# An expert feed-forward kernel: VectorE reads the expert numbers of four blocks at every fourth block

## The diff under test

Each call of `copy_weights` loaded its own expert number. Now the call of every fourth block (U = 4) loads the numbers of this block and the three after it into four registers, one after the other, and the other three calls load nothing. Where the four reach into the blocks that are planned later (NA = 33 and up), VectorE first waits for that part of the plan.

```diff
+            experts = {}
+
             def copy_weights(t):
                 if within(t, 0):
-                    e = dve.value_load(block_e[0:1, t:t + 1], min_val=0, max_val=E - 1)
+                    if t % U == 0:
+                        if t + U > NA:
+                            dve.wait_ge(s["blocks"], 2)
+                        for n in range(t, min(t + U, NB)):
+                            experts[n] = dve.value_load(block_e[0:1, n:n + 1], min_val=0, max_val=E - 1)
+                    e = experts[t]
                     reused(dve, "hid", t, WR)
                     reused(dve, "y", t, WR)
                     dve.tensor_copy(ws[:, t % WR:t % WR + 1, :], w1x[:, bass.ds(e, 1), :]).then_inc(s["w1_copy"], 1)
```

## The program it belongs to

```python
h = tok_embedding(x)                       # 32 x 128 tokens, D = 128, masked table rows
h = h + attention(layernorm(h))            # 8 heads, latent q and kv, rope, causal
h = h + ffn(layernorm(h))                  # the part that the change touches

def ffn(x):                                # E = 8 experts, K = 2 per token, hidden size 512
    h = layernorm(x) * ln_g + ln_b
    topk_vals, topk_idx = top_k(h @ w_r.T + b_r, 2)
    gates = softmax(topk_vals)
    hid = gelu(h @ W1[e] + b1[e])          # for the two experts e of each token
    y = hid @ W2[e] + b2[e]
    return x + sum_k gates[k] * y[topk_idx[k]]
```

## Baseline

| what | value |
|---|---|
| time, median of 3 | 534.28 us |
| profiled execution, its own time | 530.82 us |
| its span | 529.0 us |
| TensorE matmul busy | 409.9 us (77%), 2854 instructions |
| VectorE busy | 408.9 us (77%), 1664 instructions |
| ScalarE busy | 366.4 us (69%) |
| GpSimd busy | 306.6 us (58%) |
| 375 to 395 us: TensorE, VectorE, GpSimd busy | 19.23, 16.34, 15.50 of 20 us |
| 412 to 430 us | 18.00, 11.22, 12.81 of 18 us |
| 450 to 475 us | 25.00, 15.10, 12.64 of 25 us |
| 490 to 508 us | 17.11, 12.69, 8.73 of 18 us |
| granted TensorE clock from 375 to 518 us | 1.00 |

### Its profile

One profiled execution on the slowest core, in us unless ns is written; L12 is line 12 of the kernel. 1 busy time (PEld: TensorE's weight loads), 2 busy tenths in 40 slices (PEclk: granted clock), 3 DMA queues, 4 the chain that ended last, 5 costly groups with the idle time before them and its releaser, 6 DMA issues. The chain is left out here.

```text
span 529.0 us, 12766 instructions
## 1 busy us (share of the span) xinstructions
PE 409.9 (77%) x2854; PEld 299.5 (57%) x2884; DVE 408.9 (77%) x1664; ACT 366.4 (69%) x1362; POOL 306.6 (58%) x344
## 2 busy tenths in 40 slices
PE   3237878787787787788788688856998999999970
PEld 1114544544444444455455355444987999999960
DVE  3445998999999999999999999854784665667753
ACT  0114888788788788788887788864665777777751
POOL 5774665666666656656556456551777754545531
PEclk9968999999999999999999999997999999999996
DMA  5930000000000000000000000200233233244553
GB/s 135 313 74 22 7 17 11 12 11 11 12 11 12 21 26 16 21 23 11 22 12 20 13 11 17 58 16 27 70 79 81 90 93 84 72 137 146 162 170 96
DMA packets 35450, 29.67 MB, mean 56 GB/s; under 512 B 9336, under 2 KB 30656, under 8 KB 35376
## 3 DMA queue, kind: packets, MB, share of 16 engines
q1 hardware_dynamic: 27680, 17.74, 12.7%
q0 software_dynamic: 6368, 11.04, 6.5%
q10 hardware_dynamic: 1328, 0.06, 0.2%
HBM read 16.81 MB, written 12.01 MB: 54 GB/s over the span
## 5 line engine op out<-in xcount | busy, mean ns | idle before, releaser
L450 POOL DMA_INDIRECT slots_y<-ysb,y_idx x71 | 71.0, 1000 | 65.9 <-DVE ysb L1354 59.6
L877 ACT ACTIVATE hid_b<-pj,ws 128x128 f32<-128x128 f32 x284 | 81.0, 368 | 40.4 <-PE pj L713 40.4
L713 PE MATMUL pj<-xsT_b,ws 128*128 128x128 f32 x568 | 78.5, 282 | 6.8 <-issue 5.4
L713 PEld LDWEIGHTS pj<-xsT_b,ws 128*128 128x128 f32 x568 | 70.6, 195 | 9.7 <-issue 7.8
L376 POOL DMA_INDIRECT listed_x<-hn_all,pos_all x64 | 64.9, 1014 | 16.5 <-issue 14.9
L768 ACT ACTIVATE prob<-sc,nmax,norm_w 128x128 f32<-128x128 f32 x128 | 56.9, 462 | 10.3 <-DVE nmax L1035 10.3
L1338 DVE COPY ws<-w1x 128x644 f32 x71 | 36.8, 519 | 34.3 <-DVE ysb L1354 33.4
L610 PE MATMUL pt<-pT_b,vt 128*64 128x512 f32 x128 | 35.1, 620 | 31.2 <-ACT pT_b L852 31.2
L393 POOL TENSOR_TENSOR qh<-qh,norm_w 128x128 f32<-128x128 f32 x32 | 12.8, 401 | 62.6 <-DVE norm_w L1134 62.5
L408 POOL TENSOR_TENSOR probn<-prob,linv 128x512 f32<-128x512 f32 x32 | 33.3, 1040 | 25.5 <-DVE linv L1197 25.4
L846 ACT ACTIVATE pT_b<-pt,norm_w 128x512 f32<-128x512 f32 x32 | 22.0, 687 | 35.5 <-PE pt L675 35.5
(11 more groups left out here) (225 smaller groups left out, 1136.6 us busy)
## 6 DMA issues: line engine op xcount, KB each, us to landing
xs<-listed_x SPq DMA_DIRECT2D x71, 65.0 KB
y<-slots_y SPq DMA_DIRECT2D x32, 128.0 KB, 2.3
w1x<-in_L_ffn_W SPq DMA_DIRECT2D x1, 2048.0 KB, 10.1
out<-res_all SPq DMA_DIRECT2D x32, 64.0 KB
slots_y<-ysb,y_idx POOLq DMA_INDIRECT x71, 2.5
listed_x<-hn_all,pos_all POOLq DMA_INDIRECT x64, 2.3
listed_x<-spare SPq DMA_DIRECT2D x15, 65.0 KB
uval_all<-in_L_tok_mask_u,words_T POOLq DMA_INDIRECT x32, 2.4
```

The lines of the kernel that those rows point to most:

```text
L450: pool.indirect_dma_start(slots_y, bass.IndirectOffsetOnAxis(ap=y_idx[:, n % OR:n % OR + 1], axis=0), ysb[:, n % OR, :], None).then_inc(y_ ...
L713: last = pe.matmul(pj[:, b * 512 + c * P:b * 512 + (c + 1) * P], ws[:, n % WR, c * P:(c + 1) * P], xsT[:, b, :], start=True, stop=True)
L877: last = act.activation(hid[:, b, c, :], pj[:, b * 512 + c * P:b * 512 + (c + 1) * P], ACT.Gelu, bias=ws[:, w, C_B1 + c:C_B1 + c + 1])
```

## On the chip

Run time went up by 3.4%.

The kernel takes 552.50 us with the change (median of 4 runs, 551.81 to 553.05) against 534.08 us before (median of 4, 533.26 to 534.95): 18.4 us slower, ratio 1.0344 with a 95% interval of 1.0321 to 1.0367. The forecast was 546.5 us, 539 to 552 us: the direction is right, the time lies 0.5 us above the range, and the loss is 18.4 us where 12 us were forecast. The two profiled executions lie further apart than the medians, 551.96 and 530.82 us (spans 550.1 and 529.0 us), so a sum read from the two traces has to come to 21.1 us.

The account below looks back on a forecast made before the run. TensorE was taken to bound the block loop from about 407 to 475 us. Losses of 10 us (packed), 2.5 us (mixing) and 1 us or less (start), less 1.5 us, made 12 us slower: 546.5 us, range 539 to 552.

Parts of the forecast that it names:

- Direction: Whole kernel: slower, by 12 us; chance of slower by over 0.2% 0.90.
- The rival: Register loads: the four fetches overlap, three more cost only some tenths of a us, about 531 us; chance of faster 0.07.
- Packed stretch: Blocks 20 to 52: TensorE stands still about 1.1 us per group of four, nine groups, 10 us.
- The term of 0.52 us: Each register load: 308 ns fetch, 190 ns arithmetic, 23 ns assert; three more start every fourth copy 1.56 us later.
- The slack that was taken off: Weight copy in the packed blocks: ends 0.37 us before TensorE needs it, up to 0.56 us by other blocks.
- First groups: First four groups: mostly swallowed, as VectorE there waits 3.3 us for GpSimd's scatters anyway.
- The start: Four loads at the very start: delay the end of attention by 1 us or less net.
- Mixing stage: Three groups behind the packed blocks, VectorE itself nearly full: lose about 0.8 us each, 2.5 us.
- the last group: Last group of blocks: falls before a wait for gathered slots; no size given.
- The gains of light blocks: Blocks without loads, where VectorE was late before: small gains give back about 1.5 us.

## Afterwards

### Why the prediction was wrong in size and right in direction

**What decided the time.** A load of an expert number is a chain in VectorE's own sequencer, and here no load overlapped the next: four in a row start 0.62 us apart. Four of them between the addition of block t-2's bias and the weight copy of block t+1 start that copy 2.39 us after the addition instead of 0.53 us. In the packed stretch, about blocks 17 to 49, where TensorE works without a break, it had only some 0.3 us to spare, and it stops until 0.10 us after the copy has ended: a group of four costs about 1.57 us, and the stretch 11.5 us. That the cause there is the lateness of the copy, and not VectorE's time as such, was shown by doing the copy one block earlier with the four loads kept: the gap before the copy was still 2.38 us, TensorE kept its 1.89 us a block, and eight groups between blocks 19 and 55 cost it nothing, against 12.1 us without the lead. The time was 538.6 us in place of 552.5 us; but with a load for each block the earlier copy took 529.1 us, so like with like the groups cost 9.5 us instead of 18.4 us. The half that stayed lies where lead does not help: the start of the block loop, the blocks up to 19 and those behind 55, where VectorE itself is nearly full, and, in the trace, one late fetch of rows. That the rate is per load was shown by groups of two: gap 1.15 us, 6.3 us slower than before in place of 18.4 us.

**Direction.** The forecast said that grouping removes no load, that loads run one behind the other, and that TensorE stops once in four blocks. All of that held. The rival, in which the fetches overlap and the kernel gets faster (531 us), fell with the pitch of 0.62 us.

**Packed stretch: 10 us forecast for nine groups; 11.5 us for eight, from block 17 to 49, and 12.7 us with the ninth, to block 53.** The stop was right, its size too small. The copy was to start 3 x 0.52 = 1.56 us later, and starts 1.86 us later (2.39 against 0.53). The term of 0.52 us was a sum of three instructions' durations; the time from one load to the next holds 0.1 us more between them. The slack that was taken off, 0.37 to 0.56 us, reached to the start of TensorE's product, which in the trace starts 0.10 us after the end of a copy that it waited for; what came off was 0.29 us. A group costs 1.57 us instead of 1.1 us. Two of the eight cost more (2.05 and 1.81 us), as one load in them came 0.96 us behind the one before, so together they cost 13.3 us, less 1.12 us given back at block 31, where TensorE had waited for rows anyway, and 0.7 us of small gains.

**First groups, of blocks 4 to 16: "mostly swallowed" by VectorE's 3.3 us of waits for scatters; they cost 3.9 us net.** This step failed. The waits did swallow what they could: one of 1.11 us took most of the group of block 16, which cost only 0.4 us, and one of 2.18 us gave back 1.95 us. But three groups at 1.7 to 1.8 us each are more than such waits hold; the forecast gave no price for a group here. In this stretch VectorE is the limit, and before the change a part or all of a load was already hidden behind VectorE operations in flight: the gap between addition and copy was 0.21 to 0.58 us from block 5 to 16. After, a copy without a load still has 0.21 us. So three light blocks save little, and the fourth pays all.

**The start: "1 us or less"; it cost 3.4 us.** This step failed too. With blocks 0 to 3 loading for themselves the first addition came 22.39 us after the last score reduction, as before (22.40 us), against 25.79 us with the change. 2.0 us are the three further loads in front of the last tile's softmax, the second fetch longer than the usual ones (416 ns). The rest went with TensorE at 0.50 of its clock after 3.08 us of idle time; no run held the clock apart. The forecast was a net figure, but nothing won the delay back: up to block 66 it stayed whole.

**Mixing stage, the last blocks, where VectorE also adds up results: 2.5 us for three groups forecast, 0.8 us each; they cost 1.7 to 2.0 us each.** This price failed too, for the same reason as at the first groups. From block 49 to 66 four groups cost 7.2 us, and the other blocks gave back 2.0 us. Then 3.1 us came back at block 67, where the kernel before had waited for gathered slots; the forecast let only the last group fall into that wait. The gains of light blocks, 1.5 us in the forecast, were these 2.0 us and the 0.7 us of the packed stretch. So the forecast's total came nearer than its terms by luck: the 3.1 us of block 67, which it did not have, offset a part of what it priced too low.

The Trainium skill, page "Runtime: NRT & Kernel Launch", section "Instruction fetch mechanics", puts a register load at about 200 ns a register, in bulk too. By that figure, as an estimate, three further loads would have been 0.6 us. In this kernel, whose loads read on-chip memory, the fetch alone is 303 ns and the whole chain 0.62 us, three of them 1.86 us, so here the measurement decides.

### What to carry to other kernels

A register load is not made cheaper by bringing several together: here each took 0.62 us of the sequencer in a row, and spread out a part of it was hidden behind the engine's own operations. Read the time from one to the next, not the sum of the instructions' durations, and ask what stands right behind it: here the copy had 0.3 us to spare, only what exceeded it cost, and a burst wastes the slack of the blocks between. If such loads must be grouped, give the consumer a block of lead first; that took away about half of the loss here, the part where TensorE was the limit. The lead alone, with single loads, was the fastest of the kernels here (529.1 us, ratio 0.9937).

### What was not expected of the hardware

- Four register loads in a row: 0.62 us apart, with 303, 186 and 23 ns for their three parts, and the first fetches of the stage 553 and 416 ns. In three of the later groups one load came 0.96 to 0.99 us behind the one before it; why stays open.
- A product of TensorE that waited for a weight copy started 0.10 us after the end of the copy, in each group of blocks 20 to 56.
- The addition that stands before a copy without a load leaves 0.21 us of idle time, with the 57 to 71 ns of the copy's own register arithmetic inside it; no saved load brought the gap below that.
- A delay of 2.0 us at the end of attention became 3.4 us, with TensorE's granted clock at 0.50 from 354 to 358 us.
- With groups of two the weight copy behind a pair took about 0.65 us instead of 0.50 us, in each pair from block 34 to 50. The cause stays open.
